# Top-2 experts in two segments, rows scattered into per-expert regions, and the last batch's end chain placed between expert tiles

**Profile.** The page is one execution under the profiler, slowest core; times in us unless marked ns, Lnnn a source line. Parts: engine busy times, 40 slices in busy tenths (PEclk is TensorE's granted clock), DMA queues, the critical chain, the costliest instruction groups (busy, mean ns, idle before and its releaser), DMA issues.

```text
span 434.4 us, 7318 instructions
## 1 busy us (share of the span) xinstructions
PE 295.0 (68%) x2023; PEld 213.5 (49%) x2023; DVE 236.6 (54%) x958; ACT 195.8 (45%) x451; POOL 201.5 (46%) x266
## 2 busy tenths in 40 slices
PE   0507689999898898988986853038969778876000
PEld 0305366755565655655553432017858778765000
DVE  3407867896679556777751132882533343332472
ACT  1403355686556755567566513014543454443441
POOL 9600033773315513155424533216787777774142
PEclk9958989999999789999999885557998999999555
DMA  2761245113588116111000000001111121131711
GB/s 75 111 136 25 50 114 165 53 52 91 161 240 241 51 28 194 52 48 51 28 2 3 0 24 3 24 0 49 50 33 54 50 52 53 51 57 36 193 48 49
DMA packets 29496, 30.39 MB, mean 70 GB/s; under 512 B 4355, under 2 KB 20274, under 8 KB 29458
## 3 DMA queue, kind: packets, MB, share of 16 engines
q1 hardware_dynamic: 26962, 24.82, 21.4%
q0 software_dynamic: 2496, 5.12, 4.6%
HBM read 17.66 MB, written 10.94 MB: 66 GB/s over the span
## 4 chain that ended last, share of the span: by engine, by line
PE 44%; DVE 16%; issue 9%; POOL 9%; ACT 8%; SPq 7%; DMA 5%; ACTq 0%; POOLq 0%; DVEq 0%
PE S L900 7%; PE O L724 7%; PE X L890 7%; PE S L707 6%; PE X L689 6%; DVE junk L1166 3%; POOL y_rows L591 2%; ACT probs L1078 2%; PE M L734 2%; POOL probs L586 2%; ACT probs L1032 1%; DMA probs<-h_rows,take_from 1%; SPq L325 1%; PE M L764 1%; DMA qx<-probs 1%
## 5 line engine op out<-in xcount | busy, mean ns | idle before, releaser
L1166 DVE CUSTOM_DVE_ANT_0 junk<-X,mask 128x512 f32<-128x512 f32 (+3 forms) x256 | 113.2, 487 | 52.7 <-PE X L689 52.3
L1032 ACT ACTIVATE probs<-S 128x512 f32<-128x512 f32 x160 | 89.2, 604 | 58.1 <-PE S L707 58.1
L465 POOL TENSOR_SCALAR_AFFINE_SELECT probs<-probs 128x512 f32<-128x512 f32 (+1 forms) x80 | 43.8, 551 | 141.0 <-ACT probs L1032 140.8
L689 PE MATMUL X<-kx,qx 126*128 126x512 f32 (+3 forms) x256 | 74.3, 346 | 22.2 <-DMA qx<-probs 13.6
L707 PE MATMUL S<-qx,kx 128*128 128x512 f32 (+3 forms) x256 | 78.5, 374 | 5.1 <-ACT probs L1032 4.9
L1078 ACT ACTIVATE probs<-X,cols 128x128 f32<-128x128 f32 x156 | 44.7, 371 | 53.3 <-PE X L890 53.3
L689 PEld LDWEIGHTS X<-kx,qx 126*128 126x128 f32 x256 | 48.5, 199 | 34.5 <-DVE maxes L1166 16.5
L707 PEld LDWEIGHTS S<-qx,kx 128*128 128x128 f32 x256 | 43.0, 197 | 23.7 <-ACT probs L1032 10.8
L900 PE MATMUL S<-w2s,probs 128*128 x312 | 44.5, 287 | 9.9 <-ACT probs L1078 8.4
L586 POOL DMA_INDIRECT probs<-h_rows,take_from x39 | 37.9, 972 | 25.4 <-DVE put_to L1387 13.8
L591 POOL DMA_INDIRECT y_rows<-probs,put_to x39 | 38.9, 998 | 14.8 <-issue 8.6
(11 more groups left out here) (222 smaller groups left out, 374.6 us busy)
## 6 DMA issues: line engine op xcount, KB each, us to landing
kx<-k_rows SPq DMA_DIRECT2D x12, 256.0 KB, 2.7
qx<-q_rows SPq DMA_DIRECT2D x48, 64.0 KB, 2.4
q_rows<-q_out SPq DMA_DIRECT2D x9, 256.0 KB, 3.0
k_rows<-k_out SPq DMA_DIRECT2D x9, 256.0 KB, 3.0
w1s<-in_L_ffn_w SPq DMA_DIRECT2D x2, 1024.0 KB, 5.8
w2s<-in_L_ffn_w SPq DMA_DIRECT2D x4, 512.0 KB, 7.6
v_pad<-y_rows SPq DMA_DIRECT2D x8, 256.0 KB, 4.9
xs<-in_L_attn_x SPq DMA_DIRECT2D x4, 256.0 KB, 3.4
```

The costliest lines, as they stand in the source:

```text
L465: pool.affine_select(out=v, in_=v, compare_op=ALU.is_ge, fill=0.0, base=0, pattern=pattern, channel_multiplier=-1).then_inc(masked, 1)
L689: mm = pe.matmul(X[:, f % 3, col:col + P * (tile + 1)], qx[0:MAX_ROW, r, head, tile * P:(tile + 1) * P], kx[0:MAX_ROW, r, 0:P * (tile + 1) ...
L1032: act.activation(probs[:, g % 2, u * 512:(u + 1) * 512], S[:, (NU * g + u) % 3], ACT.Exp, scale=SCALE).then_inc(exps, 1)
L1166: dve.tensor_tensor_reduce(out=junk[:, k % 2, 0:width], in0=X[:, f % 3, col:col + width], in1=mask[:, T - width:T], scale=1.0, scalar=LOWE ...
```

**Starting point.**

| | before |
|---|---|
| time, median of 3 (lowest, highest) | 437.01 us (433.86, 438.83) |
| the profiled execution, own time / span | 436.09 / 434.4 us |
| PE busy, share of span | 295.0 us, 68% |
| DVE | 236.6 us, 54% |
| ACT | 195.8 us, 45% |
| POOL | 201.5 us, 46% |
| chain that ended last, share on PE / DVE / issue / POOL / ACT / SP queue / DMA | 44 / 16 / 9 / 9 / 8 / 7 / 5% |
| granted TensorE clock, mean | 0.872 |

**Reference program.**

```
mod = (silu(c) @ wmod)                         # sa, ca, ga, sb, cb, gb per batch
h = layernorm(x) * (1 + ca) + sa
x = x + ga * attention(h)                      # causal, 16 heads of 8, output projection, layernorm
h = layernorm(x) * (1 + cb) + sb
logits = (h @ gate_w + gate_b) / 0.9
top 2 of 8 experts per row, softmax over these two
expert_out[e] = gelu(h @ w1[e] + b1[e]) @ w2[e] + b2[e]      # 128 -> 512 -> 128
x = x + gb * layernorm(sum of the two expert_outs by their weights)
```

**Modification.** Expert work is cut into two segments of two batches, each with its own 23 tiles (46 in all, 39 before). For each segment a DRAM buffer has a region of 1024 rows per expert and one more that stays zero; ACT's queue clears the first buffer early in the kernel, and copies the second from the first's zeros. As soon as a batch has its logits, DVE chooses its experts and ranks its pairs, PE sums the counts, and POOL scatters the batch's rows, with the pair's number as a 129th float, to their places in the regions by 8 indirect DMAs. This happens between the units of later groups for batches 0 and 1, and between tiles of the first segment for batches 2 and 3. A table tells the start of each tile, which SP loads as 128 whole consecutive rows with a plain DMA; the 129th float tells the scatter where the result row goes. The inversion by matmuls and POOL's gathers are gone. The last batch's end chain is cut into steps that stand between tiles 0 and 17, and the results of batches 0 and 1 are loaded, mixed and finished between tiles of the second segment. Several small buffers move; the end functions take the PSUM bank as an argument.

```diff
+    SEGS, SB = 2, 2
+    REGION = SB * T
+    ROWS = (E + 1) * REGION
+    ROW = C + 1
+    ST = (CHOICES * REGION + E * (P - 1)) // P
+    TILES = SEGS * ST
+    SPARE = TILES * P
     XG = 4
     YR = 4
-    BLOCKS = 8
+    RESULTS_AT = ST + 6
...
-    h2_rows = nc.dram_tensor("h2_rows", [N, C], F32)
-    y_rows = nc.dram_tensor("y_rows", [SPARE + TILES * P, C], F32)
+    x_rows = [nc.dram_tensor(f"x_rows{s}", [ROWS, ROW], F32) for s in range(SEGS)]
+    y_rows = nc.dram_tensor("y_rows", [SPARE + CHOICES * N, C], F32)
...
+            def load_tile(j):
+                s = j // ST
+                if j == 0:
+                    sp.wait_ge(pv_ps, G - 1)
+                if j % ST == 0:
+                    sp.wait_ge(table_set, s + 1)
+                    sp.wait_ge(x_put[s], 16 * SB * CHOICES * TT)
+                if j >= XG:
+                    sp.wait_ge(xg_ps, j - XG + 1)
+                    sp.wait_ge(put_set, j - XG + 1)
+                at = sp.value_load(row_i[0:1, j:j + 1], min_val=0, max_val=ROWS - P)
+                sp.dma_start(xg[:, j % XG, :], x_rows[s][ds(at, P), :]).then_inc(x_got[j % XG], 16)
+            pairs_v = y_rows[SPARE:SPARE + CHOICES * N, :].rearrange("(k n p) c -> p k n c", p=P, n=NT)
...
+            for j in range(TILES):
+                load_tile(j)
+                if j == RESULTS_AT:
+                    load_results(0)
...
+            def put_rows(b):
+                s = b // SB
+                pool.wait_ge(slots_set, b + 1)
+                pool.wait_ge(h2_row, 3 * (b + 1))
+                if b % SB == 0:
+                    pool.wait_ge(zero_in[s], 16 * (E + 1))
+                for k in range(CHOICES):
+                    for t in range(TT):
+                        pool.indirect_dma_start(out=x_rows[s][:, :], out_offset=bass.IndirectOffsetOnAxis(ap=slot_i[:, b, k, t:t + 1], axis=0),
+                                                in_=h_row[:, k, t, :], in_offset=None).then_inc(x_put[s], 16)
...
-            def gather(j):
-                if j >= XG:
-                    pool.wait_ge(xg_ps, j - XG + 1)
-                pool.indirect_dma_start(out=xg[:, j % XG, :], out_offset=None, in_=h2_rows[:, :],
-                                        in_offset=bass.IndirectOffsetOnAxis(ap=take_from[:, j:j + 1], axis=0)).then_inc(x_got[j % XG], 16)
+            def weights(s):
+                pool.wait_ge(order_set, E + 1)
+                pool.wait_ge(below_set, SB * (s + 1))
+                at = slice(TT * SB * s, TT * SB * (s + 1))
+                pool.tensor_tensor(top[:, 5, at], euler[:, at], top[:, 4, at], ALU.pow).then_inc(below_exp, 1)
...
             def scatter(j):
+                pool.wait_ge(put_set, j + 1)
                 pool.wait_ge(y_done, j + 1)
                 pool.indirect_dma_start(out=y_rows[:, :], out_offset=bass.IndirectOffsetOnAxis(ap=put_to[:, j:j + 1], axis=0),
                                         in_=yt[:, j % YR, :], in_offset=None).then_inc(y_out[j % YR], 16)
-            AHEAD = XG + 2
-            for j in range(AHEAD):
-                gather(j)
-            for j in range(TILES):
-                if j + AHEAD < TILES:
-                    gather(j + AHEAD)
-                if 4 <= j < 4 + B:
-                    pool.tensor_tensor(batch_of(xs, j - 4), batch_of(xs, j - 4), wide(bias_out, j - 4), ALU.add).then_inc(xo_set, 1)
...
+            last = B - 1
+            def side(j):
+                if j == 2:
+                    xb(last)
+                elif j == 5:
+                    put_rows(last - 1)
+                elif j == 6:
+                    inv_sqrt(y_var, vare_e, rstd_e, y_rstd, last)
+                elif j == 9:
+                    inv_sqrt(r_var, vare_e, rstd_e, r_rstd, last)
+                elif j == 11:
+                    h2_rows_of(last)
+                elif j == 13:
+                    weights(0)
+                elif j == 16:
+                    put_rows(last)
+                elif j == 19:
+                    weights(1)
+                elif ST + 3 <= j < ST + 3 + B:
+                    last_bias(j - ST - 3)
+                elif j in (ST + 11, ST + 15):
+                    final_rstd((j - ST - 11) // 4)
+                elif j in (ST + 13, ST + 17):
+                    final_gate((j - ST - 13) // 4)
+            for j in range(TILES):
+                side(j)
+                scatter(j)
+            for b in range(SB, B):
                 final_rstd(b)
-                if b > 0:
+                if b > SB:
                     final_gate(b - 1)
-            final_gate(B - 1)
+            final_gate(last)
...
+            def ranks(b, bank, free, count):
+                pe.wait_ge(free, count)
+                if b == 0:
+                    pe.wait_ge(plan_set, 9)
+                pe.wait_ge(taken_set, 2 * (b + 1))
+                sums = before[:, b % 2]
+                if b % SB == SB - 1:
+                    pe.matmul(counts_in(bank), ones[:], sums.rearrange("p (e n) -> p e n", n=TT)[:, :, TT - 1], start=True, stop=True)
+                pe.matmul(ranks_in(bank), ones[:], sums, start=True, stop=False, skip_group_check=True)
+                pe.matmul(ranks_in(bank), later[:], taken[:], start=False, stop=True, skip_group_check=True).then_inc(rank_ps, 1)
...
-            pe.matmul(ranks, later[:], taken, start=False, stop=True).then_inc(count_ps, 1)
-
-            pe.wait_ge(value_set, 2)
-            for i in range(PAIRS):
-                if i % (PAIRS // BLOCKS) == 0:
-                    pe.wait_ge(lane_hot, i // (PAIRS // BLOCKS) + 1)
-                mm = pe.matmul(found, hot_lane[:, i, :], hot_value[:, i].rearrange("p v j -> p (v j)"),
-                               start=(i == 0), stop=(i == PAIRS - 1))
-            mm.then_inc(inv_ps, 1)
...
+            def side(j):
+                last = B - 1
+                s, m = SIDE
+                if j == 0:
+                    heads(last, 0, s, exps, NU * G)
+                elif j == 1:
+                    heads(last, 1, m, lg_set, last)
+                elif j == 2:
+                    heads(last, 2, s, onorm_set, TT * last + 1)
+                elif j == 3:
+                    heads(last, 3, m, onorm_set, TT * last + 2)
+                elif j == 4:
+                    ranks(last - 1, s, onorm_set, TT * last + 3)
+                elif j == 5:
+                    end_turn(last, m, onorm_set, TT * B)
+                elif j == 6:
+                    end_project(last, s, rank_read, last)
+                elif j == 12:
+                    end_turn_x(last, m, oT_set, B)
+                elif j == 14:
+                    end_logits(last, m)
+                elif j == 17:
+                    ranks(last, s, y_norm, TT * B)
+            def values_of_last():
+                for n in range(TT):
+                    values(G - 1, n)
...
+            def clear_first(regions_of):
+                for n in regions_of:
+                    act.dma_start(regions[0][n].rearrange("(p r) c -> p (r c)", p=P), zeros).then_inc(zero_in[0], 16)
+            def clear_second(n):
+                if n == 0:
+                    act.wait_ge(zero_in[0], 16 * (E + 1))
+                act.dma_start(regions[1][n], regions[0][E]).then_inc(zero_in[1], 16)
...
+            def side(j):
+                if j == 5:
+                    end_turned(last)
+                elif j == 8:
+                    y_normalise(last, SIDE[0])
+                elif j == 11:
+                    r_normalise(last)
+                elif j == 13:
+                    end_h2(last)
+                elif j == ST + 9:
+                    firsts(0)
+                elif j == ST + 12:
+                    norms(0)
+                elif j == ST + 13:
+                    firsts(1)
+                elif j == ST + 16:
+                    norms(1)
+            for j in range(TILES):
+                gelu(j)
+                side(j)
...
+            def sum_up(b):
...
+                then(dve.tensor_tensor(place[:], sels[:, 0], sels[:, 1], ALU.add))
+                dve.tensor_copy(taken[:], place[:].rearrange("p e n -> p (e n)")).then_inc(taken_set, 1)
+                if b % SB > 0:
+                    dve.wait_ge(taken_set, 2 * b + 1)
+                    run = before[:, (b - 1) % 2].rearrange("p (e n) -> p e n", n=TT)
+                    then(dve.tensor_tensor(place[:, :, 0], place[:, :, 0], run[:, :, TT - 1], ALU.add))
+                dve.tensor_tensor_scan(before[:, b % 2], goes_on[:], place[:].rearrange("p e n -> p (e n)"), 0.0, ALU.mult, ALU.add).then_inc(taken_set, 1)
+            def find_places(b, bank):
+                dve.wait_ge(rank_ps, b + 1)
+                dve.wait_ge(taken_set, 2 * (b + 1))
+                if b % SB == SB - 1:
+                    then(dve.tensor_tensor(full[:], counts_in(bank)[0:1].unsqueeze(2).to_broadcast([1, E, REGION // P]),
+                                           steps[:].unsqueeze(1).to_broadcast([1, E, REGION // P]), ALU.is_gt))
```

(132 more changed lines are left out.)

374 lines of the change are left out of this document (163 added, 211 removed).

**Predicted.** It took the 44 us without expert work and POOL's 2.6 us a tile as the bound. 253 + 97 + 27 = 377, finish 27 makes 404, attention 6 makes 410, median 2.6 above the span: 412 us, range 399 to 425.

**Effect.** The kernel now needs 2.3% more time.

The changed kernel took 446.16 us, median of 4 runs (443.2 to 448.56), where the kernel before took 435.91 us in the same comparison (433.86 to 438.83). The ratio is 1.0227, 95% interval 1.0137 to 1.0316: slower, by 1.4 to 3.2%, where 412 us had been forecast. Where two runs are compared, the difference is that of their ratios, and by their intervals it is good to about 4 us. Single executions fall in a slower state of the chip; the medians and ranges contain them, the ratios don't.

The account below looks back on a forecast made before the run.

Parts of the forecast that it names:

- 16 row scatters between the tiles: Tile stage, POOL: 16 x 1.3 = 21 us in two blocks of 10, stalling result scatters and second-segment rows about 17 us.
- 44 us between attention and the first tile: After attention: about 44 us without expert work would go, the first tile moving from near 295.6 to about 253 us.
- the finish would fall from 37.6 to 27 us: After the last tile: two batches fewer at 5.4 us leave about 27 of 37.6 us.
- POOL would stop pacing the tiles: Tile stage: POOL, held 2.6 us a tile by two indirect DMAs, would have one scatter a tile, 1.3 us.
- the tiles would take 124 us: Tile stage: 46 tiles at 2.1 us, 97 us, plus 27 for chain matmuls, scatter stalls and finishing two batches.
- attention would take 6 us more: Before the tiles: two batches' routing on DVE, two POOL blocks and clears beside the early loads add 6 us.
- the blocks of 8 row scatters on POOL would hold attention: In attention: two POOL blocks of 10 us each, counted within the 6 us added there.
- The rival that the prediction named: Tiles 0 to 23 pace with the end chain, attention 10 us later: 455 us; slower by over 1% given 0.04.

**Why the prediction was wrong.**

The main cause of the outcome is that the work was moved out of an idle stretch into stretches that had no room for it, and that the new places stand on the path. The largest one that the forecast had no price for is DVE's routing of one batch among the max fills of group 12 (a max fill is DVE's read of the row maxima of a block of scores that PE has written): the kernel before with only these DVE instructions added (one batch in group 8, the next in group 12) took 449.1 us, 14.3 more, and the changed kernel without the opening clears got 10.9 us faster when the routing of batch 1 was left out of group 12. Moving the clears of the buffers out of the opening gave 7.9 us, and leaving out 16 row scatters between the tiles 13, which the forecast had at 17. With this routing, the opening clears and 16 row scatters all out, the kernel took 412.5 us, 5.4% less than before.

Point by point, as the prediction put it:

- **That 44 us between attention and the first tile would go: right.** The turn and first matmuls of tile 0 now stand ahead of the last value matmuls, which end at 280.5 us, and tile 1 follows at once.
- **That the finish would fall from 37.6 to 27 us with two batches fewer: right.** It took 27.2 us.
- **That POOL would stop pacing the tiles: right outside its two blocks of row scatters.** It has one scatter a tile, and waited 36.9 us for DVE's results instead.
- **That the tiles would take 124 us (97 at 2.1 us each, 27 of side work and stalls, 17 of these for the row scatters): mis-sized by 10.** They took 133.6 us from the end of the values. The kernel without the 16 row scatters of batches 2 and 3 was 13 us faster, and 9.5 us shorter in this stage by its trace, so their term was, if anything, too large; without the scatters 124 us are still left, which had been put at 107 (the tiles themselves, the chain's matmuls and the finish of two batches). PE waited 20.5 us in all for DVE's copy of a tile's first weights in this stage (0.9 in the kernel before). DVE has the choices of batches 2 and 3 and the chain's statistics in the same queue, and the sum had no term for a new instruction of each tile that takes the scatter's row numbers out of the loaded rows, 46 of them, 11.1 us of DVE. That these are the missing time is argued, not shown by a run.
- **That attention would take 6 us more for routing of two batches, two blocks on POOL and the clears: this step failed.** It took 28.7 us more. The clears cost 10.3 us until the first group was out (87.6 instead of 77.3 us); moved between the groups they cost 7.9 us less in the total. Groups 8 to 11 took 2.8 us more and groups 12 to 15 took 11.1 more; with DVE's routing added alone to the kernel before it was 1.3 and 11.6. The remaining 4.5 us stood behind the last gate logits of attention, where tile 0's matmuls come first. With the values put ahead of tile 0 the last output of attention followed these logits by 5.1 us, as before the change, and no longer by 9.7; the whole kernel's ratio was 1.0191 against 1.0227, too close to tell.
- **That the blocks of 8 row scatters on POOL would hold attention: not borne out.** With batch 1's block in and DVE's routing of that batch out, groups 12 to 15 took 46.2 us, 1.6 more than before. For the block in groups 8 to 11 no run has them apart: in the same kernel these groups took 59.0 us, 5.1 more than before.

The 6 us for attention had no row of that stage behind them. The busy shares would not have warned: DVE was busy 54% over the span and 19 of 28 us in group 12, which reads like room for 9 us of small instructions. But the max fills stand one behind the other with PE's score fills, three banks apart, and a score fill waits for the oldest. The routing came as four blocks (3.2, 1.5, 0.9 and 3.9 us, from the timeline of the changed kernel), and PE waited 1.0, 1.2 and 0.5 us for the max fills behind the first three, and 3.6 us behind the fourth. That last wait was for the division of a batch's heads, which stands behind the block in DVE's queue and reads the PSUM bank that PE needs next. The cost then grew above the 9.5 us of work, as the granted clock went from 1.00 to 0.82 in that stretch with PE waiting; it was 0.76 with the routing added alone and 1.00 with the routing out.

Routing by batch also made DVE's routing larger, not only earlier: 48 instructions of 18.8 us in all became 104 of 26.5. Before, one instruction on 128 elements for all four batches took 0.29 us; the same on a batch's 32 elements takes 0.19, four times. (Of the growth of DVE's busy time, from 236.6 to 259.0 us, the larger part is the tiles': 7.1 us for 7 more weight copies and slower ones, 11.1 for the new instruction of each tile.) The Trainium skill (VectorE: DVE Perf Modes, The TRN2 errata) says that DVE pays a fixed cost per instruction on SBUF operands, so that many small tiles pay it each. The trace agrees: a quarter of the elements costs two thirds of the time.

The rival that the prediction named (in-order engines waiting on the chain, 455 us) had a mechanism of the right kind in the wrong place. It gave 165 us to the tiles and 10 more to attention; the tiles took 133.6, and attention 28.7 more.

**What to carry to other kernels.**

Before work is moved beside another stage, take that stage's own row and ask what the engine's queue does there in order: if another engine is fed by it every 0.6 us, a block of 3 us isn't hidden by a busy share of two thirds, whatever the average says. Look also for what stands behind the block in the queue and holds a bank. Places to try are those where the feed has ended (here groups 14 and 15, which have no max fills; of the routing only the tile table was tried there, and groups 12 to 15 then took 46.2 us), or single instructions between the feeds, which no run here tried. Count DMA issues on a compute engine's queue as that engine's time, above all in the opening, and check a moved item by adding it alone to the old kernel.

**What the runs showed that was not expected.**

- The 32-element instruction on DVE took 1.01 us at 218.28 us, and 0.18 us when the same line ran 3.5 us later (221.82). In the first case POOL was in its 128x512 tensor_tensor (218.06 to 220.56). In the kernel before with DVE's routing added it was the same, 1.12 us at 206.01 beside POOL's at 205.80. The max fills beside it kept their 0.69 us. The Trainium skill (SBUF — State Buffer, Who interferes with whom) says that a DVE instruction with two SBUF inputs contends with a GpSimd instruction that reads SBUF. The trace agrees for this one, which reads two SBUF operands (pick and top), but the overlap alone doesn't decide: a second instruction of two SBUF operands took 0.19 us at 219.33, within POOL's stretch, and one with a single SBUF input (L1352, 128x32) took 0.55 us at 217.47 beside POOL and 0.17 us at 285.46 with POOL idle.
- Nine clears of 516 KB, 4.6 MB in all, cost 10.3 us in the opening. Moved among groups 0 to 8, with the nine others beside them from group 3 on, the first group was out at 76.5 us (77.3 before), the first gate logits came 70.6 us behind it (70.9 before), and the two stretches from logits to logits that follow took 57.3 and 56.2 us, 0.6 and 0.5 more than in the changed kernel, where two runs with the same code in such a stretch differ by 1.8. The same bytes were dear in the opening, where they held ACT's activations and the loads that PE's first score fill waits for (39.61 us instead of 32.68), and nearly free among the groups.
